# A counts matrix built from one-hot products on TensorE instead of byte scatters, in a two-layer graph network

### Which function is being tuned?

```python
# layer 0
x_t = leaky_relu(x @ W1n + b1n) @ W2n + b2n          # per node
e_t = leaky_relu(edge_attr @ W1e + b1e) @ W2e + b2e  # per edge
agg = segment_sum(x_t[src] * e_t * dp_scale, dst)
y   = layernorm(x + (layernorm(x + agg * res_w) * gamma + beta))
# layer 1: two hops over the same edges with loops
deg = in-degree by dst + 1;  w = deg[row]**-0.5 * deg[col]**-0.5
h = y
for _ in range(2):
    h = segment_sum(w * h[col], row)                 # row = src, col = dst
out = layernorm(y + h @ W.T + b)
```

### Which lines change?

The byte scatters, the zero fills (all but one block), the comparison of edges and the row windows are taken out. `counts` gets a new layout with 98 + 25 = 123 blocks of rows that are used (FULL), one more for the round number: a row per node (its edges in the tile in which the node's run begins behind the tile's first destination) and a row per tile (for the tile's first destination). Each row of the matrix therefore belongs to one tile, named in `row_tile`, and one destination, named in `row_dst`. For each block of 128 rows, during group g of the edge stage:

- GpSimd gathers 128 rows of 1024 bytes from a new table `edge_rows` (`gather_tiles`): one row of the table is a tile, with the 128 destinations and the digits of the 128 sources. It does this once per group, after 25 gathers.
- VectorE makes `key` (the source digit, spoilt where the destination differs), TensorE turns it (`turn_keys`), and ScalarE copies it so that each value stands twice side by side (`copy_keys`, `pairs`).
- In 8 batches of 16 rows, VectorE marks two digits in one-hot form, in two operations: 16x128 and 16x98 bf16 (`mark_digits`). TensorE multiplies the two one-hot matrices of each row, 128x128 by 128x98 (`count_rows`, 128 per group), four to a PSUM bank, in two banks that alternate. ScalarE copies each bank to bytes (`copy_counts`, 32 copies of 128x392 per group).
- SyncE stores the block with one DMA (`store_block`): 128 partitions x 128 rows x 98 bytes, so 16,384 runs of 98 bytes.

The one-hot matrices of the visits are made by one operation per step in place of one per tile. The gathers take their indices from `src_i`, loaded once. `x` is loaded ahead of the edge stage. A hop starts on the blocks of which parts are ready (`first_hop_sweep`); the moving operand of the first 98 blocks is the nodes' own parts, that of the last 25 is gathered by 25 indirect DMAs per hop. Both hops run as one sweep each over all 124 blocks. The preparation of digits and rows is new, and interleaved with the node network.

```diff
-            def put_cells(first, last):
-                for t in range(first, last):
...
-                    e.indirect_dma_start(
-                        out=put_to,
-                        out_offset=bass.IndirectOffsetOnAxis(ap=cell[:, t:t + 1], axis=0),
-                        in_=weight[:, t:t + 1], in_offset=None).then_inc(s_put[q], 16)
+            def gather_tiles(k):
+                if k >= 2:
+                    e.wait_ge(s_vb, turn_use(k - 2, 1) + 1)
+                e.indirect_dma_start(
+                    out=trow[:, k % 2, :], out_offset=None, in_=edge_rows,
+                    in_offset=bass.IndirectOffsetOnAxis(ap=row_tile[:, k:k + 1], axis=0),
+                ).then_inc(s_tg[k % 2], 16)
...
+            for g in range(G - 1):
+                gather_tiles(g)
+                gather_nodes(g + 1)
+
+            for h in range(2):
+                for ig in range(IG):
+                    e.wait_ge(s_pst[ig], 16 * (h + 1))
+                for s in range(TB):
                     e.indirect_dma_start(
+                        out=hop_in[h][:, B + s, :], out_offset=None, in_=hop_parts[h],
...
+            def store_block(k, q):
+                e.wait_ge(s_ev, last_use(k) + (1 + 2))
+                e.dma_start(counts[bass.ds(k * P, P), :].rearrange("v (a b) -> a v b", b=B), stage[:, q, :, :])\
+                    .then_inc(s_cst[q], 16)
...
+            def copy_counts(i, g, q, j):
+                k = 1 - q
+                if j == 0:
+                    e.wait_ge(s_cst[k], (i - (1 - q)) * 16 + 16)
+                for c in range(V // VB):
+                    e.wait_ge(s_vb, bank_use(g, j, c) + 1)
+                    v = V * j + VB * c
+                    nc.scalar.activation(stage[:, k, v:v + VB, :].rearrange("p v n -> p (v n)"),
+                                         compared[:, c % 2, 0:VB * B], ACT.Copy).then_inc(s_ev, 1)
...
+            def count_rows(g, q, j):
+                e.wait_ge(s_oh, batch(g, j) + 1)
+                for c in range(V // VB):
+                    e.wait_ge(s_ev, bank_use(g, j, c) + 1)
+                    for n in range(VB):
+                        mm = nc.tensor.matmul(compared[:, c % 2, n * B:(n + 1) * B], HOH[:, j % 2, VB * c + n, :],
+                                              BOH[:, j % 2, VB * c + n, :], start=True, stop=True)
+                    mm.then_inc(s_vb, 1)
...
+            def group_products(i, g, q):
+                layer2(g, 0)
+                layer2(g, 1)
+                if leaves(g):
+                    count_rows(g - 1, 1 - q, 6)
+                    count_rows(g - 1, 1 - q, 7)
+                if (t := group_before(i, g, q)) is not None:
+                    e.wait_ge(s_low, through(step(t[0], S - 1)))
+                    sum_by_node(e, regs, *t, 0, parts_2[:, t[1]])
+                layer1_ahead(i, g, q, 2)
+                layer1_ahead(i, g, q, 3)
+                if builds(g):
+                    count_rows(g, q, 0)
+                    count_rows(g, q, 1)
...
-                    for k in range(Q * s, Q * s + W_OF[s]):
-                        i = nc.vector.tensor_scalar(OH[:, k, :], window[:, :], local[:, q, k:k + 1],
-                                                    None, ALU.is_equal)
-                    i.then_inc(s_marks[s], 1)
+                    w = W_OF[s]
+                    nc.vector.tensor_tensor(
+                        OH[:, tiles(s), :].rearrange("p k (e t) -> p k e t", t=2),
+                        window[:, :].rearrange("p (e t) -> p e t", t=2).unsqueeze(1).to_broadcast([P, w, P // 2, 2]),
+                        local[:, q, tiles(s), :].unsqueeze(2).to_broadcast([P, w, P // 2, 2]),
+                        ALU.is_equal).then_inc(s_marks[s], 1)
...
+            def mark_digits(g, q, j):
...
+                for c, (to, iota, w) in enumerate(((HOH, iota_share, P), (BOH, iota_b, B))):
+                    ins = nc.vector.tensor_tensor(
+                        to[:, j % 2, :, :].rearrange("p v (e t) -> p v e t", t=2),
+                        iota[:, 0:w].rearrange("p (e t) -> p e t", t=2).unsqueeze(1).to_broadcast([P, V, w // 2, 2]),
+                        pairs[:, 1 - q, c, V * j:V * (j + 1), :].unsqueeze(2).to_broadcast([P, V, w // 2, 2]),
+                        ALU.is_equal)
+                ins.then_inc(s_oh, 1)
...
+            def group_work(i, g, q):
                 if (t := group_before(i, g, q)) is not None:
+                    mark_and_add(e, regs, *t, 0, dst_i, tab, D + 1)
                 for s in (0, 2):
+                    message(i, g, q, s)
+                    message(i, g, q, s + 1)
+                    mark_digits(g, q, 2 * s)
                     make_rest(g, q, s)
                     make_rest(g, q, s + 1)
+                    leaky_ahead(g, q, s + 2)
+                    leaky_ahead(g, q, s + 3)
+                    mark_digits(g, q, 2 * s + 1)
                     make_low(g, q, s)
                     make_low(g, q, s + 1)
-                e.wait_ge(s_same, through(step(g, S - 1)))
-                with nc.allow_low_precision(reason="a count of at most 128 is exact in a byte"):
-                    nc.vector.tensor_reduce(weight[:, bass.ds(g * K, K)], same[q], AX.X, ALU.add).then_inc(s_eq, 1)
+                    mark_digits(g, q, 2 * s + 2)
+                    if s == 0 and turns(g):
+                        make_key(i, g, q)
+                    mark_digits(g, q, 2 * s + 3)
```

More of the change, by code:

```diff
@@ L247, in gnn_two_layers @@
-        row_t = tab[:, 0:T].bitcast(i32)
-        tile_no = arena[:, TAB_W + WORK_W:TAB_W + WORK_W + T].bitcast(i32)
-        whole = work[:, 0:GE].bitcast(i32)
-        norms = X_flat[:, 0:GE]
-        digit = [H_all[:, :, :].rearrange("p b f -> p (b f)")[:, a * GE // 2:(a + 1) * GE // 2].bitcast(bf16)
-                 for a in range(3)]
-        DIGIT_ROWS = [r for k in range(4) for r in ([6 + k], [2 + k])] + [[0, 10], [1, 11]]
-        N_DIGITS = len(DIGIT_ROWS)
-        rng_d = sb("rng_d", [1, 1, P], i32)
+        rng_d = sb("rng_d", [1, 1, P], i32)
@@ L391, in tiles, with over_groups @@
             return slice(Q * s, Q * s + W_OF[s])
-        def over(e, count, body, apart=0):
+        def over_groups(e, body, apart=0):
             for i in range(apart):
@@ L687, in load_counts @@
+            store_block(FULL - 1, (FULL - 1) % 2)
+            e.wait_ge(s_fill0, 16)
+            for q in range(2):
+                e.wait_ge(s_cst[q], 16 * ((FULL + 1 - q) // 2 + 1))
+            def load_counts(h, ig):
+                n0 = rounds_before(h, ig)
+                with e.Fori(0, ROUNDS) as n:
                     for a in range(RING):
@@ L1066, in layer2, with turn_keys, layer1_ahead @@
                 mm.then_inc(s_l2, 1)
+            def count_rows(g, q, j):
[6 more added lines that the diff above has]
+                    mm.then_inc(s_vb, 1)
+            def turn_keys(g, q):
+                e.wait_ge(s_key, g + 1)
+                for c, t in enumerate((key[:, :], trow[:, q, P + P // 2:EDGE_W].bitcast(bf16))):
+                    e.wait_ge(s_ev, turn_use(g, c) + 1)
+                    nc.tensor.matmul(compared[:, c, 0:P], t, ident_b[:, :], start=True, stop=True).then_inc(s_vb, 1)
+            def layer1_ahead(i, g, q, s):
+                if (t := ahead(g, q, s)) is not None:
+                    if t[2] == 0:
+                        e.wait_ge(s_ea[1 - q], (i + 1 + q) * 16)
+                    layer1(*t)
             e.wait_ge(s_b3, 1)
@@ L1149, in transpose_h2 @@
+            first_hop_sweep(0)
+            for ig in range(1, IG):
+                open_banks(0, ig)
+                hop(0, ig, 0, ROUNDS)
+                close_banks()
             def transpose_h2(ig, part):
```

1182 lines of the change are left out of this document (487 added, 695 removed).

### What did one profiled run look like?

One profiled execution on the slowest core, in us unless ns is written; L12 is line 12 of the kernel. 1 busy time (PEld: TensorE's weight loads), 2 busy tenths in 40 slices (PEclk: granted clock), 3 DMA queues, 4 the chain that ended last, 5 costly groups with the idle time before them and its releaser, 6 DMA issues.

```text
span 9789.3 us, 125645 instructions
## 1 busy us (share of the span) xinstructions
PE 5552.3 (57%) x39252; PEld 4369.3 (45%) x39253; DVE 4429.1 (45%) x9270; ACT 2713.2 (28%) x3086; POOL 6074.2 (62%) x6293
## 2 busy tenths in 40 slices
PE   5566655555555666666600000019608877669999
PEld 2444444344434444444400000018508765469998
DVE  3655544444444655555550000017507766535555
ACT  1222222222222222222200000016405432346666
POOL 2777777777777777777777777777777773000000
PEclk9756555555555566565655555559858877779999
DMA  5777511111111111111122000015305432246665
GB/s 169 252 248 254 169 35 36 35 35 34 37 35 35 36 35 35 35 36 35 31 49 51 0 0 0 0 40 165 111 0 152 128 100 65 84 128 184 188 186 167
DMA packets 658793, 836.21 MB, mean 85 GB/s; under 512 B 295468, under 2 KB 521160, under 8 KB 657872
## 3 DMA queue, kind: packets, MB, share of 16 engines
q1 hardware_dynamic: 430816, 721.24, 23.6%
q0 software_dynamic: 200800, 103.24, 5.9%
q10 hardware_dynamic: 27018, 9.90, 0.4%
HBM read 604.47 MB, written 229.32 MB: 85 GB/s over the span
## 4 chain that ended last, share of the span: by engine, by line
POOL 57%; issue 20%; PE 16%; DVE 4%; SPq 2%; DMA 1%; ACT 0%; DVEq 0%; POOLq 0%; ACTq 0%
POOL arena L768 30%; POOL counts L782 27%; PE bank L1098 8%; PE compared L1098 4%; PE sums L1098 2%; DVE added L1469 2%; DVE arena L1460 1%; SPq L663 1%; SPq L664 1%; DMA digits<-H 1%; PE bank L989 0%; PE bank L1000 0%; SPq L562 0%; PE bank L997 0%; DVE H L1469 0%
## 5 line engine op out<-in xcount | busy, mean ns | idle before, releaser
L768 POOL DMA_INDIRECT arena<-node_rows,idx x3125 | 2988.7, 956 | 1089.1 <-issue 951.8
L782 POOL DMA_INDIRECT counts<-weight,cell x3125 | 3050.3, 976 | 953.2 <-issue 953.2
L901 ACT ACTIVATE arena<-arena 128x1792 bf16<-128x1792 uint8 x864 | 1463.0, 1696 | 2821.7 <-DMA arena<-counts 2148.8
L1098 PE MATMUL compared<-arena 128*128 (+1 forms) x6944 | 1199.1, 256 | 1767.9 <-DVE arena L1460 1708.3
L1460 DVE TENSOR_TENSOR arena<-arena,sums 128x1792 bf16<-128x1792 uint8 x420 | 842.3, 2019 | 1780.6 <-DMA arena<-counts 1749.3
L1098 PE MATMUL bank<-arena 128*128 (+1 forms) x13888 | 1531.9, 257 | 0.0
L1098 PEld LDWEIGHTS compared<-arena 128*128 128x128 bf16 x6944 | 643.0, 102 | 1823.4 <-issue 1700.4
L1098 PEld LDWEIGHTS bank<-arena 128*128 128x128 bf16 x13888 | 1258.3, 103 | 12.0
L864 ACT ACTIVATE H<-bank 128x512 bf16<-128x512 f32 x500 | 252.9, 506 | 3330.9 <-DVE bank L1366 3330.9
L1366 DVE TENSOR_TENSOR bank<-bank,arena 128x512 f32<-128x512 f32 x500 | 292.6, 585 | 1788.6 <-DMA arena<-node_rows,idx 1525.6
L1054 PE MATMUL bank<-b2e,ones_b 3*128 3x512 bf16 x500 | 249.0, 498 | 1063.4 <-DVE H L1376 1063.4
(11 more groups left out here) (231 smaller groups left out, 5313.1 us busy)
## 6 DMA issues: line engine op xcount, KB each, us to landing
arena<-counts SPq DMA_DIRECT2D x1736, 224.0 KB
counts<-X SPq DMA_DIRECT2D x124, 1568.0 KB
arena<-in_edge_attr SPq DMA_DIRECT2D x125, 448.0 KB
arena<-node_rows,idx POOLq DMA_INDIRECT x3125, 2.5
counts<-weight,cell POOLq DMA_INDIRECT x3125
arena<-hop_parts SPq DMA_DIRECT2D x248, 48.0 KB, 1.8
hop_parts<-OH ACTq DMA_DIRECT2D x14, 672.0 KB, 4.4
digits<-H SPq DMA_DIRECT2D x12, 781.2 KB
```

The costliest lines, as they stand in the source:

```text
L768: e.indirect_dma_start(out=rows[:, q, k, :], out_offset=None, in_=node_rows, in_offset=bass.IndirectOffsetOnAxis(ap=idx[:, q, k:k + 1], ax ...
L782: e.indirect_dma_start(out=put_to, out_offset=bass.IndirectOffsetOnAxis(ap=cell[:, t:t + 1], axis=0), in_=weight[:, t:t + 1], in_offset=No ...
L901: nc.scalar.activation(ring[:, a, :, :], raw[:, a, :, :], ACT.Copy).then_inc(s_conv[a], 1)
L1098: mm = nc.tensor.matmul(o, ring[:, a, b, :], moving, start=False, stop=False)
```

### How long did it take before?

| what | value |
|---|---|
| median of 3 runs | 9789.38 us |
| span of the profiled execution | 9789.3 us |
| TensorE busy (matmul) | 5552.3 us, 57% |
| VectorE busy | 4429.1 us, 45% |
| ScalarE busy | 2713.2 us, 28% |
| GpSimd busy | 6074.2 us, 62% |
| mean granted TensorE clock | 0.668 |
| DMA | 836.21 MB, mean 85 GB/s |

### What happened to the run time?

The kernel now needs 19.1% less time.

The changed kernel takes **7920.8 us** in the median of 4 runs (7918.6 to 7926.2); the kernel before, beside it, 9790.4 (9789.0 to 9792.7). The ratio is 0.8091, with a 95% interval from 0.808 to 0.8103: 19% faster. The profiled execution took 7920.4 us, so its lines stand for the median.

A forecast was written before the change was run, and what follows sets the result against it. GpSimd, 37.2 us a group, was taken as the longest engine, with waits making 40. The sum 195 + 125 x 40 + 25 + 103.5 + 3.5 + 22 + 2140 + 28 gave 7517 us; range 6900 to 8650.

The forecast's parts named there:

- The term of 25 us behind the last gather: Between the edge stage's last gather and the norms: 44 us before, 25 once the load of x moves ahead.
- 37.2 forecast: GpSimd's time per edge-stage group: 32.5 us for 26 indirect DMAs plus 4.7 us held by VectorE.
- the forecast's 4.7: Time per group that VectorE's two-input operations, eight batches and a visit's four, hold GpSimd's indirect DMAs: 4.7 us.
- the rival in which GpSimd isn't held: Edge stage: short VectorE operations let gathers through; other orders still need 34.5 us a group, 6830 us; chance 0.06.
- Mutual blocking: Rival, edge stage: VectorE's two-input operations and GpSimd's indirect DMAs exclude each other, 45 us a group, 8140 us; chance 0.08.
- The step that halved the price for 2-byte input: VectorE's one-hot operations: half the f32 two-input rate, 0.53 ns an element, so 1.17 and 0.92 us.
- A busier TensorE is granted more clock: TensorE in the edge stage: clock 0.79 at 68% busy, 0.97 at 97%, shrinking its 37.8 us group to perhaps 35.
- perhaps 35: TensorE's time per edge-stage group, in us, after a higher granted clock shrinks 37.8.
- the store bounds: Rival: at 42 ns a run, read and written, the counts store sets T at 49, 8640 us; chance 0.08.
- slower than before: Rival: 98-byte store runs sharing lines with the next partition's cost 51 ns, 58 us a group; chance 0.05.
- T: Time of one of 125 edge-stage groups: 40 us taken, ends 36 and 46; total 2517 + 125 T.
- its slack, 37.2 - 28.7: VectorE's spare time beside GpSimd's group, covering some 6 us of waiting for `layer1` in one-visit groups, not two-visit ones.

The follow-up runs named there:

- experiment 1: Changed kernel with each partition's staged block stored in one 12,544-byte stretch instead of 98-byte runs (other output, same work): 7684.6 us, ratio 0.7847.
- Experiment 6: Kernel of experiment 1 with VectorE making only the high digit's one-hot matrix (counts wrong): 7299.0 us, ratio 0.7447.
- experiment 12: Changed kernel with one-hot operations reading each key once and repeating it along the row, without the pattern of pairs: 9031.8 us, ratio 0.9234.
- experiments 2 to 4: Changed kernel with the digits' roles swapped, storing 128-byte runs, counts at 0, 32 and 2 bytes past alignment: 7781.2, 7775.4 and 8177.6 us.
- experiment 4: Kernel of experiment 2 with the counts matrix 2 bytes further in memory: 8177.6 us, ratio 0.8343.
- experiments 7, 8, 10 and 11: Kernel of experiment 2 with orders of layer1, sums and `count_rows` changed, in the last also VectorE's rows broken up: 7704.4, 7840.8, 7814.3, 7807.8 us.
- experiment 7: Kernel of experiment 2 with TensorE's layer1 of steps 2 and 3 ahead of `count_rows` 6, 7 and the sums: 7704.4 us, ratio 0.7865.
- experiment 11: Kernel of experiment 7 with sums between `count_rows` 6 and 7, and VectorE's low part of step s+1 between one-hot pairs: 7807.8 us, ratio 0.7964.
- experiment 2: Changed kernel with the digits' roles swapped, so the store has 12,544 aligned runs of 128 bytes: 7781.2 us, ratio 0.7949.

### Why was the forecast right, and where it was not?

**Outside the edge stage** nearly all held. The first gather is at 181 us (195 forecast); from the first norm operation to the first parts 103.2 us (103.5); from TensorE's start in the first hop to the end of the second 7892.6 - 5724.5 = 2168 us (2162, with the wait of 22, which measured 25.0); 27.8 behind (28). The difference of 403 us between forecast and profiled execution is in between: from the first gather to the norms lie 5436 us in place of 125 x 40 + 25 = 5025, 411 more (14 less at the start, 6 more in the hops). The term of 25 us behind the last gather was 66, because GpSimd, not being the bound, ends its work a good group ahead of VectorE; so I compare the stage as a whole: 79 x 43.0 + 46 x 44.4 = 5439.

**GpSimd: 37.2 forecast.** 26 x (1.114 + 0.30) = 36.8 in the changed kernel, so the one-sided hold was real. But GpSimd was not the bound: it waits 6.5 us a group, and that the sum came out is in part luck. Where nothing else holds it (experiment 1), a gather takes 1.20 us and GpSimd's group is 40.0, so the hold is 7.5 us on top of 32.5, and the forecast's 4.7 was too small. Experiment 6 shows the cause by its removal, and with it the rival in which GpSimd isn't held (6830 us) falls.

**Mutual blocking** falls too. Of the larger one-hot operations, the 619 that started with a gather in flight took 1213 ns in the mean and the 364 others 1224; the smaller ones took 967 and 962. And the operation of 6.75 us on two SBUF tensors took as long behind the edge stage of the changed kernel, with GpSimd at rest, as it did before beside a scatter. The exclusive lock of the Trainium skill (SBUF — State Buffer, SBUF: two separate sides) that makes the loser block showed its one half here, on GpSimd, and not the other.

**VectorE and ScalarE.** One-hot operations 1.22 and 0.97 us (1.17 and 0.92), the copy 0.50 (0.49). The step that halved the price for 2-byte input was sound, and experiment 12 shows on what it hangs: the pairs.

**TensorE** was forecast over 80% busy at a clock above 0.70; it is 73 to 78% at 0.61 to 0.65. Between 2500 and 3500 us it waits 220.2 us for ScalarE to empty the banks, 9 us a group; part of that is ScalarE's own wait for the store, and between 4500 and 5500 us, where the store isn't waited for, it is 80.8 us, 3.6 a group (4.8 forecast). "A busier TensorE is granted more clock" was not what the rows said: the earlier trace rows has 0.60 at 65% busy beside 0.79 at 68%, and this stage is granted 0.61 to 0.65 at 73 to 78%. My "perhaps 35" had no basis; the groups were granted between 0.58 and 0.74, and what decides it stays open.

**The store is the step that failed.** The forecast took 21 ns a run from the row of 256-byte packets: "each run costs mostly its own overhead". It is 41.8 ns by the pace (44.6 by the packets' own times, some of which overlap), and 1024 runs are 42.8 us, above every engine's sum. The rival "the store bounds" named this bound, and its sign (ScalarE waiting for `s_cst` at batch 0) is in the trace. That its price, 42 ns for "read and written", is the measured one is luck: it is a mean, not the cost of each run. By the trace's records of single packets, 3000 to 3500 us, 81% of the runs of 98 bytes took about 13 ns, as 82% of the aligned runs of 128 bytes did, and 8% took 100 ns or more and hold two thirds of the time. What such a run waits for isn't shown. The rival "slower than before" named the cause that experiments 2 to 4 bear out, runs that share lines with the next partition's, at 51 ns. The rival "the store bounds" gave T = 49, because 6 us of other transfers were put on top; the group took 43.0, so they fit in beside the runs. The price hangs on where a run begins and ends, and the row of 256-byte runs could not show that: they began at multiples of 256. The Trainium skill (DMA: Bandwidth & Descriptors, Specifications) says that transfers below 512 bytes are read, modified and written; length alone doesn't decide the price here, since runs of 128 bytes, all below that size, took 15.8, 23.4 or 52.9 ns by place. Which boundary it is between 4 and 32 bytes wasn't tried, nor was the side that reads: in experiment 4 only the address in DRAM moved, while 98-byte runs are off in SBUF as well.

**Groups with two visits** were to need a little more than the others, which 40 held as a mean: 44.4 was measured, whatever the store did. There "its slack, 37.2 - 28.7, just covers that in groups of one visit, not in those of two" was right in kind, and its size, 4.4 us in 46 groups, 202 us in all, was left out of T. VectorE's wait of 7.3 us a group for the sums of the first visit fits that, but which chain sets these groups isn't shown: experiments 7, 8, 10 and 11 didn't shorten them as expected, and their length goes with the clock. With the store's 3.0 us in 79 groups (237) and less the 25 us that lie inside the last group, that makes 414 of the 411 measured.

So the number was 5% low by two errors of the same sign: the price of a run, and the second visit left out of T. With the store in long runs, groups with one visit take the 40 us of the forecast, with GpSimd as their bound. The forecast reached 40 another way, from GpSimd's 37.2 and some waiting of VectorE and TensorE, so that this number is met is luck in part.

**A version that beats both**, and computes the same, is experiment 7: 7704 us, 0.7865 of before and 2.7% under the change as made.

### What carries over to other kernels?

Price a scattered store by the place of its runs as well as by their number and length: lay out the digits so that runs begin and end at multiples of 32 bytes or more (32 bytes off cost nothing here, 2 bytes off cost 400 us), even if that makes the producing engine's instructions longer. A gather on GpSimd beside two-input SBUF work on VectorE is held until that work ends (0.94 us alone, 1.20 in the mean beside it), so a schedule that moves such operations changes GpSimd's time though no instruction of it was touched. And behind a store of many dear runs, the engine that issues the next transfer stands still in it (41 us here, 0.34 with long runs): what is behind it in that queue is as late as the big one.

### What did the runs show of the hardware that was not expected?

- Time of an engine for one packet of the store's queue, by place: 128 bytes at multiples of 128, 15.8 ns; 32 bytes off, 23.4; 2 bytes off, 52.9; 98 bytes at multiples of 98, 45.9. The dear means come from a few long packets: four in five of the packets that lie 2 bytes off took about 13 ns too.
- Two queues with such runs at once move fewer of them: 47.5 ns a run against 41.8 from one.
- Gathers landed 17.4 us behind their issue with the store at work, against 2.5 with aligned runs, and next to nothing waited for them (VectorE 4 times, 21.2 us in all): a group's gathers are issued a group ahead.
- TensorE's granted clock, and with it the length of a group with two visits, can differ between stretches of one execution: 0.66 and 47.8 us, 0.73 and 44.4 us (experiment 11).
- A gather can be held by a whole row of VectorE's operations. In the kernel of experiment 2, GpSimd and VectorE:

```profile
3002.58 5.19 POOL L577 DMA_INDIRECT arena<-node_rows,arena  x1 [0.30 <-issue]
```

```profile
3002.57 0.95 DVE L1202 TENSOR_TENSOR U<-iota_share,arena 128x1568 bf16<-128x1568 bf16 x1
3003.46 1.21 DVE L1202 TENSOR_TENSOR U<-iota_b,arena 128x2048 bf16<-128x2048 bf16 x1
3004.59 0.33 DVE L1188 SCALAR_TENSOR_TENSOR key<-arena,row_dst 128x128 bf16<-128x128 f32 x1
3004.85 0.96 DVE L1202 TENSOR_TENSOR U<-iota_share,arena 128x1568 bf16<-128x1568 bf16 x1
3005.74 1.21 DVE L1202 TENSOR_TENSOR U<-iota_b,arena 128x2048 bf16<-128x2048 bf16 x1
```

It ended at 3007.77, 0.82 us behind the last of five operations with two SBUF inputs; at 3021.80 in the same trace another one was let through after the first of two. What decides between the two stays open.
